# FP4 feed-forward stage: the next group's shifted rows are turned ahead of the last group's down products

**Profiler page.** One profiled execution on the slowest core, in us unless ns is written; L12 is line 12 of the kernel. 1 busy time (PEld: TensorE's weight loads), 2 busy tenths in 40 slices (PEclk: granted clock), 3 DMA queues, 4 the chain that ended last, 5 costly groups with the idle time before them and its releaser, 6 DMA issues. The chain is left out here.

```text
span 2373.7 us, 44269 instructions
## 1 busy us (share of the span) xinstructions
PE 2015.7 (85%) x14065; PEld 1389.2 (59%) x14065; DVE 1698.9 (72%) x3550; ACT 1237.6 (52%) x2353; POOL 655.5 (28%) x524
## 2 busy tenths in 40 slices
PE   4776999999869999999999989999898856666656
PEld 2443666666547777777777666666666633333333
DVE  5665888888667787877878558778888846565565
ACT  2443555555466767667676445555555533333332
POOL 0330000000045555555555411221212203323232
PEclk9997999999979999999999989999999967777777
DMA  6664222222100000000000000000000000000000
GB/s 204 170 179 113 79 76 75 79 75 75 37 1 1 1 0 0 0 0 0 0 0 0 1 1 0 0 0 0 0 0 0 0 1 4 13 9 9 9 9 18
DMA packets 108418, 73.58 MB, mean 31 GB/s; under 512 B 13720, under 2 KB 105072, under 8 KB 107728
## 3 DMA queue, kind: packets, MB, share of 16 engines
q1 hardware_dynamic: 104488, 66.66, 9.7%
q10 hardware_dynamic: 3880, 6.28, 0.8%
HBM read 45.64 MB, written 27.26 MB: 31 GB/s over the span
## 5 line engine op out<-in xcount | busy, mean ns | idle before, releaser
L1143 POOL TENSOR_TENSOR b_hidlow<-b_hid,b_hidhigh 128x512 fp32r<-128x512 f32 x272 | 350.7, 1290 | 335.2 <-ACT b_hidhigh L1186 335.2
L872 ACT ACTIVATE a_prob<-a_t 128x512 f32<-128x512 f32 x384 | 208.4, 595 | 171.5 <-PE a_t L753 171.5
L911 DVE TENSOR_REDUCE a_negmax<-a_s 128x4 f32<-128x1024 f32 (+1 forms) x192 | 234.4, 1223 | 44.4 <-PE a_s L727 42.3
L1206 ACT ACTIVATE b_act_g<-b_g 128x512 f32<-128x512 f32 x272 | 162.3, 597 | 167.4 <-PE b_c L1099 164.5
L1317 DVE TENSOR_TENSOR b_gu<-b_act_g,b_u 128x512 f32<-128x512 f32 x256 | 174.6, 682 | 90.8 <-ACT b_act_g L1206 90.7
L1186 ACT CAST b_hidhigh<-b_hid 128x512 fp32r<-128x512 f32 x272 | 167.7, 616 | 45.0 <-DVE b_hid L1326 44.1
L1326 DVE TENSOR_TENSOR b_hid<-b_gu,b_c 128x512 f32<-128x512 f32 x256 | 174.3, 681 | 4.2
L1110 PE MATMUL b_out<-b_hidhigh,b_wdhigh 128*128 128x512 f32 x272 | 154.1, 567 | 1.4 <-POOL b_hidlow L1143 1.4
L1675 POOL TENSOR_TENSOR c_adtu<-upto,c_adt 128x512 f32<-128x512 f32 x64 | 64.7, 1041 | 259.7 <-DVE c_adt L1754 259.7
L684 POOL COPY a_vst<-v 128x256 f32 (+1 forms) x32 | 12.8, 400 | 416.6 <-PE a_oT L778 416.6
L1510 PE MATMUL c_p<-wconv,c_hpad 128*128 128x256 f32 x512 | 124.3, 393 | 0.0
(11 more groups left out here) (340 smaller groups left out, 5100.6 us busy)
## 6 DMA issues: line engine op xcount, KB each, us to landing
parts_q<-a_partq SPq DMA_DIRECT2D x128, 128.0 KB, 2.3
a_qst<-parts_q SPq DMA_DIRECT2D x128, 128.0 KB
a_kst<-parts_k SPq DMA_DIRECT2D x256, 48.0 KB
parts_k<-a_partk SPq DMA_DIRECT2D x48, 128.0 KB, 2.4
a_kst<-parts_k SPq DMA_DIRECT2D x128, 32.0 KB
out<-xT SPq DMA_DIRECT2D x16, 256.0 KB, 2.0
xT<-in_xT ACTq DMA_DIRECT2D x1, 2048.0 KB, 14.0
xT<-in_xT SPq DMA_DIRECT2D x1, 2048.0 KB, 16.5
```

What stands on the lines that cost most here:

```text
L872: nc.scalar.activation(out, src, ACT.Exp, scale=float(HD) ** -0.5).then_inc(exp_done, 1)
L911: nc.vector.tensor_reduce(out, src, X, ALU.max, negate=True).then_inc(max_done, 1)
L1143: nc.gpsimd.tensor_tensor(hidp[1][:, slot, :], hid[:, (p + s) % 2, :], hidp[0][:, slot, :].bitcast(F32), ALU.subtract).then_inc(hlow_done, 1)
L1206: nc.scalar.activation(act_g[:, (p + s) % 2, :], ps_g[(p + s) % 2][:], ACT.Silu).then_inc(silu_done, 1)
```

**Timings so far.**

| | before |
|---|---|
| median of 3 runs | 2373.75 us (2373.71 to 2374.68) |
| profiled execution | 2375.82 us, span 2373.7 us |
| TensorE busy over the span | 2015.7 us (85%) |
| VectorE busy over the span | 1698.9 us (72%) |
| ScalarE busy over the span | 1237.6 us (52%) |
| GpSimd busy over the span | 655.5 us (28%) |
| mean granted TensorE clock | 0.928 |
| from 2000 to 2355 us (in the FP4 stage): TensorE busy | 227.72 of 355 us |
| the same stretch: VectorE busy | 212.96 us |
| the same stretch: granted clock | 0.76 |

**Task.**

```python
def fp4_quant_dequant(x):
    xb = x.reshape(shape[:-1] + (shape[-1] // BLOCK, BLOCK))
    scale = jnp.max(jnp.abs(xb), axis=-1, keepdims=True) / 6.0
    scale = jnp.maximum(scale, jnp.float32(1e-12))
    xn = xb / scale
    idx = jnp.searchsorted(_MID, jnp.abs(xn))
    q = _GRID[idx] * jnp.sign(xn) * scale
    return q.reshape(shape)

def fp4_linear(x, w):
    return jnp.einsum('bsk,nk->bsn', fp4_quant_dequant(x), fp4_quant_dequant(w))
...
gate = fp4_linear(x, w_gate)          # 128 -> 352
y = fp4_linear(x, w_up)               # 128 -> 352
h = jax.nn.silu(gate) * y
return fp4_linear(h, w_down)          # 352 -> 128
...
h = _layernorm(x, axis=-1) * (1 + cb) + sb
x = x + gb * _L1_ffn_ref(h, L1_ffn_w_gate, L1_ffn_w_up, L1_ffn_w_down)
```

**Change tried.** On TensorE alone, `turn_h(i + 1)` now comes before `down(i - 1)` and no longer after it. No instruction is added or removed, and the other engines' programs stay as they are. The body of group 0 has no `down`, and the last body has no `turn_h`, so 14 of 16 bodies change.

```diff
@@ -1950,9 +1950,10 @@
                     spread(i + 1)
                 if not first:
                     turn_hidden(i - 1, 1)
-                    down(i - 1)
                 if left:
                     turn_h(i + 1)
+                if not first:
+                    down(i - 1)
                 turn_hidden(i, 0)
                 if left:
                     turn_x(i + 1)
```

**Estimate beforehand.** The prediction took the once-per-group loop, with the down matmuls in TensorE's in-order queue, as the bound. From 2373.75 us it took about 74 (order 63 to 70, clock 4 to 7): 2300 us, range 2280 to 2313.

**Outcome.** Faster: a run takes 3.8% less time than it did.

The changed kernel takes 2283.19 us (median of 4 runs, 2279.11 to 2285.56) against 2374.22 us before (4 runs): ratio 0.9615, 95% interval 0.9598 to 0.9631, 91 us less. The profiled execution took 2281.32 us, with a span of 2279.2 us against 2373.7 us: 94.5 us less, and 93.8 of them lie in the fourteen changed groups.

What follows compares the result with a forecast made beforehand.

Steps and rivals of the forecast that it cites:

- The loop and its length: Group-to-group loop: the down matmuls stand inside it; body 0, without them, shows its length, 22.7 us against 27.2.
- The gain of the order: Turn and VectorE's start on it: 4.5 to 5.0 us earlier a group, 63 to 70 us over fourteen.
- Fit beside the quantising: TensorE during quantising: 4.5 us of down products and the hidden turn fit in 6.2 us.
- The way to the other side: Later down products hold back the hidden rows' turn and the turn back: 14 times 0.7 us, 2384 us; slower 0.02.
- VectorE does not bind: VectorE, busy some 17 us of a group, doesn't bind at 22.7 us.
- The clock: TensorE, idle in shorter stretches: higher clock in some groups, 0.3 to 0.5 us each, 4 to 7 in all, up to 30.
- the first gate, up and centre products: On the path after quantising: 4.41 us at a granted clock of 0.50, half that at full clock.

**Why the prediction was right, and where a term was too small.**

**The main cause.** The change made the kernel 91 us faster (2374.2 to 2283.2 us) mostly because TensorE, which runs matmuls in program order, no longer makes the loop from one group to the next (the chain of steps that must end before the next group can start) wait for the down products, six matmuls that the loop doesn't need. The turn, TensorE's transpose of the next group's rows, closes that loop and used to stand behind them. VectorE's idle time ahead of its first operation on the turned rows fell from 5.98 to 0.93 us a group, 70.7 of the 93.8 us that fourteen groups lost. The Trainium skill, "PSUM — Partial Sum Buffer", section "Engine vs sequencer instructions", says that matmuls start and complete in program order; both traces agree: before, with the down products ahead of it, the turn started 5.1 us after its rows were ready (2138.56 to 2143.64), and after the change 0.05 us.

**The loop and its length.** The prediction took the products for part of the loop because the one group that has none came in 22.7 us and the others in 27.2 us. That they lie on the loop holds: with two of the three down products left out, the old order fell from 27.2 to 24.3 us a group, while in the new order leaving them out shortened nothing. But 22.7 us was not yet the new length, which came to 20.5 us, and it moves with the clock: the first group, its program unchanged, took 21.0 us when only later groups had products left out.

**The gain of the order.** Forecast: 4.5 to 5.0 us a group, 63 to 70 us. Measured: 5.05 us a group, 70.7 us, just above it. The turn took 0.66 us and not the 1.1 us that it takes at the low clock in the first group, so VectorE's start came at the early end of what was forecast.

**Fit beside the quantising.** Forecast: 4.5 us of down products and the hidden turn fit in 6.2 us. They do: TensorE is still idle for 0.98 us ahead of the turn back (the transpose of the rows once they are rounded) with the products at their slowest (4.54 us), and for 2.66 us with them at 2.85 us. The way to the other side (the products hold back the turn of the hidden rows, 2384 us) did not come about. VectorE does not bind either; it is busy 214 of 270 us, 16 us of a group of 20.5.

**The clock: the term that was too small.** The prediction counted 0.3 to 0.5 us a group, 4 to 7 us, for a higher TensorE clock, and allowed up to 30 us if nearly all groups found it up. Measured: 1.65 us a group (6.70 less 5.05), 23.1 us. That is nearly all of the distance between the forecast 2300 us and the measured 2283 us; without the allowance the sum's own terms reach down to 2297 us only, and it is the allowance that has the measured time inside the range of 2280 to 2313 us. The direction and the reason held: TensorE's long idle stretches in a group, 2.97 us ahead of the down products and 5.59 ahead of the turn back, became 2.23 us ahead of the turn and 0.98 or 2.66 ahead of the turn back.

Two things were sized too small. The turn back, the transpose of the rounded rows, was counted at nothing, though it fell from 1.12 to 0.66 us in thirteen of the fourteen groups, 6.0 us in all. And the first gate, up and centre products gained more than the two or three groups' worth that 4 to 7 us stand for: in six of the fourteen groups they took 2.30 us at a granted clock of 1.00 instead of 4.41 at 0.50, 12.7 us in all, and in seven others 3.6 to 4.0 us, some 3.4 us in all. These items add up to 22 of the 23.1 us. Hence two lengths of group, about 21.2 and 19.5 us, where the removed wait alone gives 22.1.

Two runs show that the clock is a cause and not a bystander: with extra matmuls that nothing reads in TensorE's idle time, every group of the new order between the first and the last of the fourteen took 19.5 us and the kernel 2265.9 us; with two thirds of the down products taken away, the mean clock fell from 0.90 to 0.73, the groups grew to 22.2 us and the kernel took 2302.0 us.

**The two causes do not simply add.** By the groups, in us (means of the fourteen changed groups in the first row; the steady groups in the second, where the mean of the old order is 23.1 because its second group met the low clock):

| | old order | new order | difference |
|---|---|---|---|
| clock as granted | 27.17 | 20.47 | 6.70 |
| TensorE kept busy, clock full | 22.90 | 19.53 | 3.37 |
| difference | 4.27 | 0.94 | |

At full clock the down products take 2.85 us instead of 4.50, so taking them out of the loop is worth 3.37 us and not 5.05: part of the wait that was removed was itself low clock. The extra matmuls alone, with no change of order, took 60 us off the kernel before (2375.1 to 2315.0 us).

**What to carry to other kernels.**

Where an engine runs its queue in order, ask of each instruction ahead of the one that closes the loop whether the loop needs it; if not, put it behind that one, into the time in which the engine would wait for others, and check that it fits there (here 4.5 us in 6.2). A body of the loop that lacks the work, such as the first one, shows in advance that it lies on the loop, 22.7 against 27.2 us, but gives the new length only for the clock that it ran at: the groups came to 20.5 us. Then look at the granted clock of the TensorE work that stays on the loop: a removed wait also removes idle time, and faster matmuls, at a mean clock of 0.90 instead of 0.78, were worth 23 us here beside the 71 us of the wait. Adding unread matmuls to TensorE's idle time is a way to tell the two apart.

**What the runs showed of the hardware.**

- TensorE's clock fell after idle stretches much shorter than a group. In the changed kernel it went to 0.50 at about 2044.3, after 2.66 us idle, 0.66 us of the turn back, 0.77 us idle and half a microsecond of gate products; it came back at about 2047.6, after 3.3 us of unbroken matmuls. In two other groups it fell at the gate products with only 0.98 us idle ahead of the turn back. With the idle stretches of the new order filled down to about 0.5 us each, 0.77 us ahead of the gate products staying, the mean over 270 us is 1.00. The Trainium skill, "TensorE: Matmul & The Clock Gate", section "What's actually happening", says that the low clock is the default state and activity releases it; these runs agree in direction: the two kernels with extra matmuls in the idle stretches have a clock of 1.00 over 270 us, the new order without them 0.90, and the same with two thirds of the down products gone 0.73. The number of matmuls alone does not decide it: that last kernel ran 630 of them in those 270 us, and the kernel before ran 560 with the clock at 0.78.
- The two lengths of group mostly take turns. Thirteen of the changed kernel's groups have down products in them. In the five where these ran at full clock (2.85 us), TensorE was idle for 2.66 us ahead of the turn back, and the next gate products fell to half clock every time. In the eight where they ran mostly at half clock (about 4.5 us), it was idle for about 0.98 us, and the next gate, up and centre products ran at full clock six times; twice they fell to half clock all the same. What decides those two was not found, and no run was made to steer the length.
